# Queries of the later attention steps: slots on partitions from fp16 parts, and new orders on all engines

### What does this kernel compute?

```python
Pn = rmsnorm(P, input_norm_w)                    # P: context, [32, 1500, 128]
k_proj, v_proj = Pn @ Wk.T, Pn @ Wv.T
for _ in range(3):
    sn = rmsnorm(slots, slot_norm_w)             # slots: [32, 56, 128]
    q_proj = sn @ Wq.T
    scores = einsum('bkd,bmd->bkm', q_proj, k_proj) * 128 ** -0.5
    attn = softmax(scores, axis=-2)              # over the slots
    attn = attn / (sum(attn, axis=-1, keepdims=True) + 1e-6)
    updates = einsum('bkm,bmd->bkd', attn, v_proj)
    slots = gru_cell(updates, slots, ...)
x = x + slots
# then: layernorm, router over 8 experts with top 2, gelu experts (128 -> 512 -> 128), residual
```

### What was edited?

For steps 4 to 11, TensorE now multiplies the two fp16 parts of the slots (`h16`, which the gates use as well) by two fp16 parts of `wqk`, in three products, with the 56 slots on partitions as the result. ScalarE scales each partition by its slot's reciprocal root, TensorE turns the 56 x 128 result back, and the scale of the context norm goes into the split into two fp16 parts. The fp32 query product, the spreading product and VectorE's multiply are gone; `wqk` is split once. The lists of calls of all engines are in a new order; two places of TensorE's list are shown.

```diff
+        q_rows = sb("q_rows", [SLOTS, NB, D])
...
+        wqk16 = sb("wqk16", [128, 2, D], F16)
+        q_scale = sb("q_scale", [128, 1])
...
-        UPD, SUM, GATE_R, GATE_Z, GATE_XN, GATE_HN, Q_COLS, RSTD_COLS = (slice(k * SLOTS, (k + 1) * SLOTS) for k in range(8))
+        UPD, SUM, Q_COLS, GATE_R, GATE_Z, GATE_XN, GATE_HN = (slice(k * SLOTS, (k + 1) * SLOTS) for k in range(7))
+        Q_ROWS = slice(0, D)
...
-            def queries(s):
+            def sum_slots(s):
 
                 pe.wait_ge(h_squared, s + 1)
-                pe.matmul(bank_of(s)[0:SLOTS, SSQ_COL], h_sq[:, s % NB, :], ones[:, 0:1], start=True, stop=True)
-                pe.matmul(bank_of(s)[:, Q_COLS], wqk[:, :], h[:, s % NB, :], start=True, stop=True).then_inc(q_mm, 1)
-
-            def spread_rstd(s):
-
-                pe.wait_ge(h_rstd_ready, s + 1)
-                pe.wait_ge(q_copied, s + 1)
-                pe.matmul(bank_of(s)[:, RSTD_COLS], h_rstd[:, s % NB:s % NB + 1].to_broadcast([SLOTS, 128]),
-                          ident[0:SLOTS, 0:SLOTS], start=True, stop=True).then_inc(rstd_spread, 1)
+                pe.matmul(bank_of(s)[0:SLOTS, SSQ_COL], h_sq[:, s % NB, :], ones[:, 0:1], start=True, stop=True)\
+                    .then_inc(h_summed, 1)
+
+            def query_rows(s):
+
+                pe.wait_ge(h16_ready, s + 1)
+                pe.wait_ge(h_ms_ready, s + 1)
+                if s == NB:
+                    pe.wait_ge(wqk_split, 1)
+                for n, (hp, wp) in enumerate(PRODUCTS):
+                    mm = pe.matmul(bank_of(s)[0:SLOTS, Q_ROWS], h16[:, hp, s % NB, :], wqk16[:, wp, :],
+                                   start=(n == 0), stop=(n == len(PRODUCTS) - 1))
+                mm.then_inc(q_mm, 1)
+
+            def turn_queries(s):
+
+                pe.wait_ge(q_scaled, s - NB + 1)
+                pe.transpose(bank_of(s)[:, Q_COLS], q_rows[:, s % NB, :], ident[0:SLOTS, 0:SLOTS]).then_inc(q_turned, 1)
 
...
             turn_first_slots()
             query_key_product()
             first_queries()
+            value_gate_product()
+            turn_ctx(0, LO)
             turn_ctx(0, HI)
+            turn_ctx(1, HI)
+            turn_ctx(2, HI)
+            turn_ctx(1, LO)
             spread_first_rstd()
-            turn_ctx(0, LO)
-            turn_ctx(1, HI)
-            turn_ctx(1, LO)
-            value_gate_product()
-            gates_of_slots(0)
-            turn_ctx(2, HI)
+            turn_ctx(3, HI)
+            turn_ctx(2, LO)
+            turn_ctx(3, LO)
             scores(0, 0)
-            turn_ctx(2, LO)
-            turn_ctx(3, HI)
             scores(0, 1)
             scores(1, 0)
+            scores(1, 1)
+            turn_ctx(4, HI)
             shift(0, 0)
+            shift(0, 1)
+            shift(1, 0)
...
+            sum_slots(5)
+            sum_slots(6)
             shift(4, 1)
+            gates_of_slots(4)
+            query_rows(5)
+            query_rows(6)
+            gates_of_updates(3)
+            turn_queries(5)
+            turn_queries(6)
             scores(5, 0)
...
+            turn_ffn_input(0)
             update_lo(10, 1)
             update_hi(11, 0)
             update_lo(11, 0)
+            router_logits(0)
+            up(0)
             update_hi(11, 1)
             update_lo(11, 1)
+            up(1)
             gates_of_updates(10)
-            turn_ffn_input(0)
+            up(2)
             gates_of_updates(11)
-            router_logits(0)
-            up(0)
-            up(1)
-            up(2)
-            turn_slots(1)
             down(0)
...
             def sum_of_squares(s):
                 b = s % NB
+                act.wait_ge(h_summed, s - NB + 1)
+                nc.scalar.activation(h_ms[:, b:b + 1], bank_of(s)[0:SLOTS, SSQ_COL], ACT.Copy, bias=D * EPS_RMS).then_inc(h_ms_ready, 1)
+
+            def query_weights_hi():
+                act.wait_ge(wqk_ready, 1)
+                nc.scalar.mul(wqk16[:, HI, :], wqk[:, :], WQK_UP).then_inc(wqk_hi_ready, 1)
+
+            def scale_q(s):
+                b = s % NB
                 act.wait_ge(q_mm, s + 1)
-                nc.scalar.activation(h_ms[:, b:b + 1], bank_of(s)[0:SLOTS, SSQ_COL], ACT.Copy, bias=D * EPS_RMS).then_inc(h_ms_ready, 1)
-
-            def copy_q(s):
-                act.wait_ge(q_mm, s + 1)
-                nc.scalar.activation(q_cols[:, s % NB, :], bank_of(s)[:, Q_COLS], ACT.Copy, scale=key_scale[:, :])\
-                    .then_inc(q_copied, 1)
+                act.wait_ge(h_rstd_ready, s + 1)
+                nc.scalar.activation(q_rows[:, b, :], bank_of(s)[0:SLOTS, Q_ROWS], ACT.Copy, scale=h_rstd[:, b:b + 1])\
+                    .then_inc(q_scaled, 1)
 
             def qk_hi(s):
-                act.wait_ge(q32_ready, s + 1)
+                act.wait_ge(q_turned, s - NB + 1)
                 wait_reuse(act, scores_ready, halves_done(s - NB, 1))
-                nc.scalar.copy(qk[:, HI, s % NB, :], bank_of(s)[:, Q_COLS]).then_inc(qk_hi_ready, 1)
+                nc.scalar.activation(qk[:, HI, s % NB, :], bank_of(s)[:, Q_COLS], ACT.Copy, scale=q_scale[:, :]).then_inc(qk_hi_ready, 1)
...
-            def normed_q(s):
-                q = bank_of(s)[:, Q_COLS]
-                dve.wait_ge(rstd_spread, s + 1)
-                nc.vector.tensor_tensor(q, q_cols[:, s % NB, :], bank_of(s)[:, RSTD_COLS], ALU.mult).then_inc(q32_ready, 1)
+            def query_weights_lo():
+                dve.wait_ge(wqk_hi_ready, 1)
+                nc.vector.scalar_tensor_tensor(out=wqk16[:, LO, :], in0=wqk[:, :], scalar=WQK_UP, in1=wqk16[:, HI, :],
+                                               op0=ALU.mult, op1=ALU.subtract).then_inc(wqk_split, 1)
 
             def qk_lo(s):
                 dve.wait_ge(qk_hi_ready, s + 1)
-                dve.wait_ge(q32_ready, s + 1)
-                nc.vector.tensor_tensor(qk[:, LO, s % NB, :], bank_of(s)[:, Q_COLS], qk[:, HI, s % NB, :], ALU.subtract)\
-                    .then_inc(qk_ready, 1)
+                nc.vector.scalar_tensor_tensor(out=qk[:, LO, s % NB, :], in0=bank_of(s)[:, Q_COLS], scalar=q_scale[:, :],
+                                               in1=qk[:, HI, s % NB, :], op0=ALU.mult, op1=ALU.subtract).then_inc(qk_ready, 1)
```

More of the change, by code:

```diff
@@ L503, in _ @@
             scores(2, 1)
+            shift(2, 0)
+            turn_ctx(7, HI)
+            turn_ctx(7, LO)
+            shift(2, 1)
+            gates_of_updates(0)
+            gates_of_slots(2)
+            scores(3, 0)
             update_hi(1, 0)
             update_hi(1, 1)
-            gates_of_updates(0)
+            update_hi(2, 0)
+            scores(3, 1)
+            shift(3, 0)
             update_lo(1, 0)
-            turn_ctx(7, HI)
             update_lo(1, 1)
[L510 to L518, removed]
+            sum_slots(4)
+            shift(3, 1)
             update_hi(2, 1)
@@ L560, in _ @@
             update_lo(5, 1)
-            scores(7, 0)
-            scores(7, 1)
-            queries(8)
             shift(7, 0)
+            gates_of_slots(7)
+            sum_slots(8)
+            shift(7, 1)
+            update_hi(6, 0)
+            query_rows(8)
             gates_of_updates(5)
[L566 to L569, removed]
+            turn_queries(8)
             update_hi(6, 1)
@@ L574, in _ @@
             scores(8, 1)
-            queries(9)
+            update_hi(7, 0)
             shift(8, 0)
-            gates_of_updates(6)
-            update_hi(7, 0)
-            spread_rstd(9)
             update_hi(7, 1)
-            gates_of_slots(8)
-            shift(8, 1)
+            sum_slots(9)
             update_lo(7, 0)
             update_lo(7, 1)
+            query_rows(9)
+            shift(8, 1)
+            gates_of_updates(6)
+            turn_queries(9)
+            gates_of_updates(7)
+            gates_of_slots(8)
             scores(9, 0)
             scores(9, 1)
-            queries(10)
-            gates_of_updates(7)
+            update_hi(8, 0)
             shift(9, 0)
+            gates_of_slots(9)
             shift(9, 1)
-            spread_rstd(10)
-            update_hi(8, 0)
             update_lo(8, 0)
-            gates_of_slots(9)
+            sum_slots(10)
             update_hi(8, 1)
-            scores(10, 0)
+            sum_slots(11)
+            query_rows(10)
+            query_rows(11)
             update_lo(8, 1)
-            queries(11)
-            scores(10, 1)
-            shift(10, 0)
+            turn_queries(10)
             update_hi(9, 0)
-            spread_rstd(11)
-            gates_of_updates(8)
             update_hi(9, 1)
             update_lo(9, 0)
+            turn_queries(11)
+            scores(10, 0)
+            scores(10, 1)
             scores(11, 0)
+            update_lo(9, 1)
+            shift(10, 0)
             shift(10, 1)
-            update_lo(9, 1)
+            gates_of_updates(8)
+            shift(11, 0)
+            gates_of_updates(9)
+            gates_of_slots(10)
```

(181 more changed lines are left out.)

498 lines of the change are left out of this document (213 added, 285 removed).

### What does the profiler show before the change?

How to read it: one execution, slowest core, us unless ns; L and a number is a source line. 1 busy time by engine, 2 the same in 40 slices (tenths; PEclk the granted TensorE clock), 3 DMA queues, 4 the chain that set the end, 5 groups by cost and what they waited for, 6 DMA issues and landing times.

```text
span 120.9 us, 5697 instructions; the slowest of 8 cores (118.9 to 120.9 us)
## 1 busy us (share of the span) xinstructions
PE 94.6 (78%) x1920; PEld 85.0 (70%) x1920; DVE 97.9 (81%) x312; ACT 88.0 (73%) x243; POOL 67.7 (56%) x104
## 2 busy tenths in 40 slices
PE   0028065588579999999999899999696997999991
PEld 0005043367469989899887898888695987899981
DVE  0446798989899988898989978898987569998792
ACT  3015749789999988778878894979885688877820
POOL 3200044859759679887987987899982602005000
PEclk9999999999999999999999999999999589999999
DMA  1799999999000000000000000000000000000000
GB/s 44 85 298 303 338 244 291 407 309 323 35 5 0 5 5 5 3 5 5 0 8 0 8 5 0 5 8 0 8 3 0 5 3 5 0 5 0 24 0 22
DMA packets 2268, 8.53 MB, mean 71 GB/s; under 512 B 384, under 2 KB 960, under 8 KB 1728
## 3 DMA queue, kind: packets, MB, share of 16 engines
q1 hardware_dynamic: 1952, 7.96, 22.1%
q10 hardware_dynamic: 288, 0.20, 0.8%
HBM read 8.05 MB, written 0.11 MB: 68 GB/s over the span
## 4 chain that ended last, share of the span: by engine, by line
PE 54%; issue 13%; DVE 12%; DMA 9%; ACT 7%; POOL 1%; SPq 1%; DVEq 1%; ACTq 0%; POOLq 0%
PE unit_ps L462 9%; DMA ctx_raw<-ctx 9%; PE score_ps L353 8%; PE score_ps L447 7%; PE unit_ps L411 5%; PE unit_ps L388 5%; PE unit_ps L333 2%; PE unit_ps L400 2%; PE unit_ps L290 2%; PE score_ps L361 2%; PE unit_ps L393 2%; PE unit_ps L403 2%; PE unit_ps L339 2%; ACT ctx_cols L671 2%; DVE ctx_rows L1233 2%
## 5 line engine op out<-in xcount | busy, mean ns | idle before, releaser
L1084 POOL TENSOR_TENSOR attn<-soft,attn 125x336 f16<-125x336 f32 x24 | 20.1, 841 | 3.6 <-ACT attn L752 3.2
L290 PE MATMUL unit_ps<-ident,ctx_rows 128*128 128x128 f16 x96 | 9.3, 245 | 9.1 <-ACT ctx_rows L691 5.4
L353 PE MATMUL score_ps<-qk,ctx_cols 128*128 128x56 f16 x432 | 14.4, 187 | 0.9 <-ACT ctx_cols L695 0.4
L290 PEld LDWEIGHTS unit_ps<-ident,ctx_rows 128*128 128x128 f16 x96 | 6.7, 108 | 11.2 <-issue 11.1
L353 PEld LDWEIGHTS score_ps<-qk,ctx_cols 128*128 128x128 f16 x432 | 13.1, 96 | 1.6 <-issue 1.3
L447 PE MATMUL score_ps<-ycols,w_t 128*128 128x112 f16 x192 | 12.8, 228 | 0.9 <-DVE hidden L1369 0.7
L1043 POOL TENSOR_TENSOR ctx_raw<-ctx_raw,ctx_rstd 128x768 f32<-128x768 f32 x6 | 10.6, 1770 | 5.0 <-DVE ctx_rstd L1222 3.2
L462 PE MATMUL unit_ps<-w_t,hidden 128*128 128x128 f16 x192 | 12.8, 219 | 0.2 <-issue 0.2
L1283 DVE SCALAR_TENSOR_TENSOR soft<-score_ps,rden 125x336 f32<-125x336 f32 x24 | 11.9, 501 | 1.1 <-DVE rden L1277 0.5
L752 ACT CAST attn<-soft 125x336 f16<-125x336 f32 x24 | 11.2, 471 | 2.2 <-DVE soft L1283 1.8
L1273 DVE TENSOR_REDUCE den<-score_ps 125x6 f32<-125x336 f32 x24 | 11.9, 495 | 1.1 <-ACT score_ps L747 1.1
(11 more groups left out here) (142 smaller groups left out, 259.9 us busy)
## 6 DMA issues: line engine op xcount, KB each, us to landing
w_raw<-w1t SPq DMA_DIRECT2D x2, 1024.0 KB, 17.9
w_raw<-w2t SPq DMA_DIRECT2D x2, 1024.0 KB, 21.8
ctx_raw<-ctx SPq DMA_DIRECT2D x2, 768.0 KB, 12.2
ctx_raw<-ctx SPq DMA_DIRECT2D x2, 384.0 KB, 7.7
ctx_raw<-ctx SPq DMA_DIRECT2D x1, 672.0 KB
gru_sb<-gru_wt SPq DMA_DIRECT2D x1, 384.0 KB, 11.0
qkv_sb<-wqkv ACTq DMA_DIRECT2D x1, 192.0 KB, 7.9
x_in<-x SPq DMA_DIRECT2D x1, 112.0 KB, 2.7
```

The costliest lines, as they stand in the source:

```text
L290: mm = pe.transpose(bank[:, c * D:(c + 1) * D], ctx_rows[:, j // 2, part, (j % 2) * HALF + c, :], ident16[:, :])
L353: mm = pe.matmul(score_ps[:, 2 * (s % 2) + half, c * SLOTS:(c + 1) * SLOTS], ctx_cols[:, 2 * b + half, cp, c, :], qk[:, qp, b, :], start=( ...
L1084: nc.gpsimd.tensor_tensor(attn[0:TP, s % ARING, LO, chunks_of(half)], soft[0:TP, s % SRING, chunks_of(half)], attn[0:TP, s % ARING, HI, ch ...
```

### How fast was the old version?

| | before |
|---|---|
| median of 3 runs | 123.3 us (122.87 to 123.31) |
| span of the profiled execution, slowest core | 120.9 us (cores 118.9 to 120.9) |
| TensorE matmul busy | 94.6 us (78%) |
| TensorE weight load busy | 85.0 us (70%) |
| VectorE busy | 97.9 us (81%) |
| ScalarE busy | 88.0 us (73%) |
| GpSimd busy | 67.7 us (56%) |
| chain that ended last | TensorE 54%, issue 13%, VectorE 12%, DMA 9%, ScalarE 7% |

### Did it help?

New time over old: 1.044, so slower.

The changed kernel takes 129.38 us (median of 4 runs, 128.07 to 130.88) against 123.09 us on the same chip: slower, with a ratio of 1.044 (95% interval 1.038 to 1.050). The predicted 122.0 us and the range up to 124.3 us both miss it. Two of the four runs (130.4 and 130.9 us) were in a slower state that some executions of any kernel here show, so the ratios in this document compare only the others, here 128.1 and 128.4 us.

What follows compares the result with a forecast made beforehand. The prediction took TensorE to set the pace between about 40 and 90 us. It summed 1.4 - 0.5 + 0.4 = 1.3 us gained, from 123.3 to 122.0 us, range 119.9 to 124.3 us.

Steps and rivals of the forecast that it cites:

- The work saved on TensorE: Steps 4 to 11: three fp16 products replace one fp32 query product, 0.18 us less a step, eight times, 1.4 us gained.
- this work sets the pace: Between about 40 and 90 us TensorE was taken to set the pace, busy 9.90 of 10.00 us in 50 to 60 us.
- the way from new slots to the next scores keeps its length: Later steps: ScalarE's scaling replaces VectorE's multiply (1.7 us in all), so the chain stays as long; nothing booked.
- The new orders: Start: first scores behind the fourth half's low-part turning, 0.5 us lost; end: expert products ahead of last two gates, 0.4 gained.
- The strongest way to a slower kernel: Start: first scores some 3 us later with nothing making it up, outweighing the 1.4 us: 124.9 us; slower overall given 0.22.

### Why was the prediction wrong?

The main cause of the slower kernel is its new lists of calls, whose price the prediction put at nearly nothing. With the changed kernel's lists kept and its query rows made from fp32, so that TensorE waits for no fp16 parts there, it took 128.7 us, 5.1% more than the kernel before, as slow as with them (4.4% more). The same queries from fp32 (slots on partitions, scaled and turned back) on the kernel before's lists took 123.15 us, 0.8% more. So the new lists cost over 4%. With the old query form on the new lists it took 133.3 us.

Going back to the old lists does not help while the fp16 parts stay: there the whole new form took 129.7 us. Either of the two, the new lists or the early need of the fp16 parts on the old lists, is enough for the whole loss, and only with both taken out did it go. That the lists were rearranged because of the parts is likely, but no run shows it.

By the medians of the cores, the last expert products end 5.8 us later. TensorE has no product under way for 27.2 us in the changed kernel and 22.4 us in the one before: 4.8 us of new idle time. The products themselves take 1.0 us more in sum, though the query work of seven steps shrank by 1.9 us, partly since the first four score groups run at 45 to 47 ns a product, where in the kernel before all but the first ran at 26.

Point by point:

- **The work saved on TensorE, forecast at 1.4 us: right in sign, and larger than booked.** The query work of steps 5 to 11 fell from 6.49 to 4.62 us, or 0.27 us a step, where 0.18 was booked. The three fp16 products hold the chain for 0.28 us, not 0.18; in return the turning takes one pass and 0.20 us, not the two passes and 0.35 us that were booked. These two misses partly cancel, which was luck.
- **That this work sets the pace: wrong as it was used.** TensorE was busy for 9.90 of 10 us between 50 and 60 us, but only as its list had every product's inputs ready in time. In the changed kernel it is 8.92 us. A saving on an engine that is full counts only while the engine stays full.
- **That the way from new slots to the next scores keeps its length: right for the changed kernel, and yet it hid a cost.** It takes 5.05 us a step there and took 5.37. The forecast compared the number of stops and left out that the query now needs both fp16 parts of the slots. In the kernel before, GpSimd finished the low part 2 to 9 us after the query product had begun, for the gates alone. Brought forward on the kernel before's lists, the fp16 parts alone cost 8.5 us (130.6 against 122.15 us), and the scaling by partition and turning alone cost 1.0 us (123.15). The changed kernel has the way short on rearranged lists, and these cost about as much.
- **The new orders, booked at -0.5 us and +0.4 us: this is the step that failed.** Two places were priced and the rest of the lists taken as free. Up to step 4's scores 4.9 us were lost, not 0.5. From there to the last gate products TensorE idled for 6.0 us instead of 3.3; one wait for finished slots, which the new list puts ahead of the last attention products, is 2.1 us of it. The end did gain, more than forecast: from the last gate products to the last expert products it takes 20.8 us instead of 24.6, partly since three groups of expert products already ran ahead of them. Those gates come 9.7 us later, though, and the end 5.8 us later.
- **The strongest way to a slower kernel, first scores 3 us late and 124.9 us: the right sign and the wrong cause.** They came 5.0 us late, but with the start put back as it was up to 37 us the kernel took 4.8% more than the one before, as without. At step 4 it had lost 3.9 us again. Two things in the new list stand there. It has the turning of the last context half ahead of step 0's gate products, where TensorE then waited twice for 1.3 us (core 3). And it holds the gate products of step 1 behind the query rows of step 4 (49.0 us instead of 41.6), and takes steps 5 and 6 as a pair: in the kernel before the batches followed each other by about 5 us, and with the start put back their scores come at 57.7 and 58.6 us, where they came at 51.1 and 56.8. How much each of these costs was not measured alone.

A second finding hid behind the first. Seven of VectorE's instructions in the first 45 us are stretched, by 4.9 us in sum, each while GpSimd holds SBUF; in the kernel before none is. It looked like the cause, as VectorE has hardly a gap in that stretch. With three edits against it (the first queries kept in PSUM, one call of GpSimd held back, one call of VectorE moved ahead), the fourth score group started 3.4 us earlier, yet the kernel took 4.1% more than the one before, no less than the changed kernel within the intervals. These edits left 3.4 us of the stretching; with the start put back 0.8 us were left, and the time did not come back either. What was gained in the start was lost in waits that the lists hold further on, and in the clock behind them. With the three edits TensorE waited 2.1 us for VectorE's maxima of step 1 (behind the moved call, itself stretched from 0.94 to 1.85 us), and its mean granted clock between 30 and 40 us was 0.83. With the start put back it was busy for 6.1 of 10 us between 30 and 40 us, and had a mean clock of 0.83 in the next 10 us, where the changed kernel and the one before have 1.00 (core 3 in each).

The Trainium skill (SBUF — State Buffer, "Who interferes with whom") says that a VectorE instruction with two inputs in SBUF contends with a GpSimd instruction that reads SBUF. It says of VectorE's two-port modes that whichever is issued first keeps the shared ports for its whole length while the other fully blocks. The traces agree with the first: the subtraction of the first queries took 1.47 us beside GpSimd's scaling of the context, and 0.39 us with one input moved to PSUM, beside GpSimd's low part of the context, which reads SBUF too.

What stays open: with lists fitted to the new form (steps single, its calls moved by a few places) it took 126.3 us, 3.4% more than the kernel before. Whether better lists bring it below was not tried, nor which single call of the new lists costs most. The fp16 parts' cost of 8.5 us is that of one placement of their calls, and it includes a lower clock: the profiled execution of that kernel has mean granted clocks of 0.932 to 0.985, where the kernel before has 0.984 to 1.000. Its last expert products end 7.6 us later than in the kernel before, and new idle time of TensorE is 3.7 us of that; the rest is products that take longer.

### What carries over to other kernels?

A change of arithmetic on a full engine is priced by what the new operands need and when, before it is priced by the operation: ask which engine makes each new input, how late that engine has made it so far, and what stands ahead of it in that engine's queue. When a change rewrites fixed lists of calls, two places don't stand for the rest, and the forecast should carry a wide slow side; look for work that was done early and now stands behind a later step's. A delay in the start is worth removing only once the stretch behind it has been shown not to take it back.

### What did the runs show of the hardware?

- In the changed kernel even tiny VectorE instructions are stretched beside GpSimd: one over 128x12 elements took 1.29 us where it takes 0.17, behind a GpSimd instruction of 1.77 us that had begun first, and ended 0.03 us after it (core 4). A reduction with one input beside GpSimd's scaling kept its 0.94 us.
- An fp32 turning of 56x128 is a single instruction of 0.26 us in TensorE's groups, where the fp32 product of the same shape that spreads the reciprocal root has two, of 0.28 to 0.29 us each, which overlap.
- Early score products started 49 ns apart in the changed kernel (core 5), and 26 ns apart later, though the clock column shows 1.00 in both stretches; the two paces are nearly two to one, as the clock's two levels are. Between 20 and 30 us TensorE was busy for 5.5 us there and for 7.7 us in the kernel before, where the second score group already ran at 26 ns.
- The granted clock fell behind new waits. With the start of the kernel before put back, TensorE was busy for 6.1 of 10 us between 30 and 40 us, and its mean granted clock in the next 10 us was 0.83; the kernel before was busy for 8.7 us there and kept 1.00 (core 3 in both).
